# A selective scan whose second group of four states gets its products by rows, on GpSimd and VectorE, and an earlier output projection

## The diff under test

The products of the second group of four states (scans 8 to 15 of a unit) are no longer made token-major and transposed. dt*u is stored to DRAM and read back spread over the rows into `dtu_rep` (eight blocks of 128x512), as dt is already; the four B rows of that group of states are spread with C, in a fifth slot of `c_rep`; and `make_direct` multiplies the two in place, two blocks at a time: two such instructions on GpSimd (blocks 0 to 3, in steps 24 and 28 of the unit before) and two on VectorE (blocks 4 to 7, in steps 4 and 6). These scans read their added term from SBUF. The other three groups have one product in four on VectorE and twelve on ScalarE. All spreading is issued by SyncE. The ring of decays has 11 in place of 12, GpSimd's dt*u stands at step 12 in place of 16, the gate is multiplied in place, the output projection stands at step 18 in place of 21, `end_skip` at 20 in place of 22, the turning of B and dt*u one or two steps earlier. `turn_of` numbers the transposed groups, `c_at` finds a slot of `c_rep`.

```diff
-ON_DVE = ((0,), (0, 1), (0, 1), (0,))
+TURNED = (0, 2, 3)
+DIRECT = 1
+TURNS = len(TURNED) * BLOCKS_OF_32
+ON_DVE = ((0,), (0,), (0,))
 ON_ACT = tuple(tuple((t, part) for t in range(len(on_dve), TB) for part in range(PARTS)) for on_dve in ON_DVE)
-DVE_MADE = tuple(sum(len(on) for on in ON_DVE[:j]) for j in range(QUADS + 1))
-ACT_MADE = tuple(sum(len(on) for on in ON_ACT[:j]) for j in range(QUADS + 1))
-DVE_STEPS = ((), (0,), (), (1,), (), (), (), ())
-ACT_STEPS = (((0,), (1, 2), (3, 4), (5, 6), (7, 8), (9, 10), (11,), ()),
-             ((0,), (1,), (2,), (3,), (4, 5, 6, 7), (), (), ()),
-             ((0,), (1, 2), (3,), (4, 5), (6,), (7,), (), ()),
-             ((0,), (1, 2), (3, 4), (5, 6), (7, 8), (9, 10), (11,), ()))
+DVE_MADE = tuple(sum(len(on) for on in ON_DVE[:p]) for p in range(len(TURNED) + 1))
+ACT_MADE = tuple(sum(len(on) for on in ON_ACT[:p]) for p in range(len(TURNED) + 1))
+DVE_STEPS = {25: (0, 0), 1: (1, 0), 15: (2, 0)}
+ACT_STEPS = {24: (0, (0,)), 25: (0, (1, 2)), 26: (0, (3, 4)), 27: (0, (5, 6)), 28: (0, (7, 8)), 29: (0, (9, 10)),
+             30: (0, (11,)),
+             0: (1, (0,)), 1: (1, (1,)), 2: (1, (2,)), 3: (1, (3,)), 4: (1, (4, 5, 6, 7)), 6: (1, (8,)), 7: (1, (9,)),
+             8: (1, (10,)), 10: (1, (11,)),
+             14: (2, (0, 1)), 15: (2, (2,)), 16: (2, (3, 4)), 17: (2, (5,)), 18: (2, (6, 7)), 19: (2, (8,)),
+             20: (2, (9, 10)), 21: (2, (11,))}
+POOL_DIRECT_AT = (24, 28)
+DVE_DIRECT_AT = (4, 6)
...
 SKIP_AT = (11, 15)
-SPREAD_AT = (12, 13, 14, 15)
-TURN_B_AT = 22
-TURN_DTU_AT = (22, 23)
-KEEP_B_AT = 23
-COPY_AT = (23, 24)
+TURN_B_AT = 20
+TURN_DTU_AT = (21, 22)
+KEEP_B_AT = 21
+COPY_AT = (22, 23)
+OUT_AT = 18
+END_AT = 20
 ORDER_AT = 25
 HISTORY_AT = 10
-MAKE_DTU_AT = 16
-DECAYS = 12
+MAKE_DTU_AT = 12
+DECAYS = 11
...
+        dtu_rep = s.sb("dtu_rep", [C, BLOCKS_OF_32, NT])
+        c_rep = s.sb("c_rep", [C, 2 * QUADS + 1, NT])
         carry = s.sb("carry", [C, 2, GROUPS])
-        y = s.sb("y", [C, 2, NT])
...
+            def store_c(U):
+                if U:
+                    sp.wait_ge(front_step, STEPS * U + 6)
+                    for part in range(PARTS):
+                        sp.wait_ge(c_loaded[part], 16 * U)
+                else:
+                    sp.wait_ge(first_act, 5)
+                sp.dma_start(c_dram, x_dbl[STATES - PARTS:2 * STATES + PARTS]).then_inc(c_stored, 16)
+            def spread_c(U):
+                if U >= 2:
+                    sp.wait_ge(weighed, GROUPS * U)
+                if U:
+                    sp.wait_ge(direct_pool, 2 * U)
+                    sp.wait_ge(direct_dve, 2 * U)
+                sp.wait_ge(c_stored, 16 * U + 16)
+                first = 1 - U % 2
+                for part in range(PARTS):
+                    src = c_dram.rearrange("(j n) t -> n j t", n=PARTS)[part:part + 1, first:first + QUADS + 1]
+                    sp.dma_start(c_rep[32 * part:32 * (part + 1), QUADS * (U % 2):QUADS * (U % 2) + QUADS + 1],
+                                 src.to_broadcast([32, QUADS + 1, NT])).then_inc(c_loaded[part], 16)
+            def store_dt(U):
                 sp.wait_ge(dt_ready, 2 * (U + 1))
                 sp.dma_start(dt_dram.rearrange("(h c) t -> c h t", h=2), dt[:]).then_inc(dt_stored, 16)
+            def spread_dt(U, g):
                 sp.wait_ge(dt_stored, 16 * U + 16)
+                blocks = slice(HALF_BLOCKS * g, HALF_BLOCKS * (g + 1))
+                G = 2 * U + g
+                if G >= DT_GROUPS:
+                    last_unit, last_half = divmod(G - DT_GROUPS, 2)
+                    sp.wait_ge(decayed, GROUPS * (last_unit + 1) - BLOCKS_OF_32 + HALF_BLOCKS * (last_half + 1))
+                for part in range(PARTS):
+                    sp.dma_start(dt_rep[32 * part:32 * (part + 1), G % DT_GROUPS],
+                                 dt_dram.rearrange("(k c) t -> c k t", c=32)[:, blocks]).then_inc(
+                        dt_loaded[g][part], 16)
+            def store_dtu(U):
+                sp.wait_ge(dtu_ready, U + 1)
+                if U == 0:
+                    sp.wait_ge(first_dve, 1)
                 for g in range(2):
                     for part in range(PARTS):
+                        if U:
+                            sp.wait_ge(dtu_loaded[g][part], 16 * U)
+                sp.dma_start(dtu_dram.rearrange("(h c) t -> c h t", h=2), dtu[:]).then_inc(dtu_stored, 16)
+            def spread_dtu(U, g):
+                sp.wait_ge(dtu_stored, 16 * U + 16)
+                blocks = slice(HALF_BLOCKS * g, HALF_BLOCKS * (g + 1))
+                if U:
+                    sp.wait_ge(scanned, GROUPS * (U - 1) + 8 + BLOCKS_OF_32 * DIRECT + HALF_BLOCKS * (g + 1))
+                for part in range(PARTS):
+                    sp.dma_start(dtu_rep[32 * part:32 * (part + 1), blocks],
+                                 dtu_dram.rearrange("(k c) t -> c k t", c=32)[:, blocks]).then_inc(
+                        dtu_loaded[g][part], 16)
+            for U in range(UNITS):
+                store_c(U)
+                store_dt(U)
+                spread_dt(U, 0)
+                spread_c(U)
+                store_dtu(U)
+                spread_dt(U, 1)
+                for g in range(2):
+                    spread_dtu(U, g)
...
             def make_inject(U, n):
-                j, k = n // BLOCKS_OF_32, n % BLOCKS_OF_32
+                g = turn_of(n)
+                p, k = g // BLOCKS_OF_32, g % BLOCKS_OF_32
+                turn = TURNS * U + g
                 if k == 0:
-                    pe.wait_ge(prod_dve, DVE_MADE[QUADS] * U + DVE_MADE[j + 1])
-                    pe.wait_ge(prod_act, ACT_MADE[QUADS] * U + ACT_MADE[j + 1])
-                pe.wait_ge(scanned, GROUPS * U + n + 6)
+                    pe.wait_ge(prod_dve, DVE_MADE[-1] * U + DVE_MADE[p + 1])
+                    pe.wait_ge(prod_act, ACT_MADE[-1] * U + ACT_MADE[p + 1])
+                if turn >= 3:
+                    pe.wait_ge(scanned, turned_at(turn - 3) + 9)
                 for t in range(TB):
-                    mm = nc.tensor.transpose(inject[:, (GROUPS * U + n) % 3, C * t:C * (t + 1)],
-                                             prod[:, j % 2, t, k].rearrange("p n c -> p (n c)"), consts["ident"][:])
+                    mm = nc.tensor.transpose(inject[:, turn % 3, C * t:C * (t + 1)],
+                                             prod[:, (len(TURNED) * U + p) % 2, t, k].rearrange("p n c -> p (n c)"),
+                                             consts["ident"][:])
                 mm.then_inc(injected, 1)
...
-                nc.tensor.matmul(front[:, 0], w["out"][:, 0], y[:, 0], start=True, stop=False)
-                nc.tensor.matmul(front[:, 0], w["out"][:, 1], y[:, 1], start=False,
+                nc.tensor.matmul(front[:, 0], w["out"][:, 0], gate[:, (U - 1) % 3, 0], start=True, stop=False)
+                nc.tensor.matmul(front[:, 0], w["out"][:, 1], gate[:, (U - 1) % 3, 1], start=False,
...
                         if n < GROUPS - 2:
-                            make_inject(U, n + 2)
+                            if (n + 2) // BLOCKS_OF_32 != DIRECT:
+                                make_inject(U, n + 2)
...
-                        if n == 21:
+                        if n == OUT_AT:
...
-                        act.wait_ge(gated, V - 1)
+                        act.wait_ge(out_ready, V + 1)
...
+            def make_direct(U, pair):
+                for part in range(PARTS):
+                    dve.wait_ge(dtu_loaded[1][part], 16 * U + 16)
+                    dve.wait_ge(c_loaded[part], 16 * U + 16)
+                at = dtu_rep[:, HALF_BLOCKS + 2 * pair:HALF_BLOCKS + 2 * pair + 2]
+                nc.vector.tensor_tensor(at, at, c_rep[:, QUADS].unsqueeze(1).to_broadcast([C, 2, NT]),
+                                        ALU.mult).then_inc(direct_dve, 1)
             def scan(U, n, v):
                 b, k = n // PARTS, n % PARTS
@@ -815,16 +878,22 @@
                 if k == 0:
                     dve.wait_ge(carried, BATCHES * U + b + 1)
                 dve.wait_ge(decayed, GROUPS * U + (n + 1))
-                dve.wait_ge(injected, GROUPS * U + (16 + n + 1))
-                nc.vector.tensor_tensor_scan(h[:, state_at(U, n)], decay[:, (GROUPS * U + n) % DECAYS],
-                                             inject[:, (GROUPS * U + n) % 3],
+                if n // BLOCKS_OF_32 == DIRECT:
+                    block = n % BLOCKS_OF_32
+                    ready = direct_pool if block < HALF_BLOCKS else direct_dve
+                    dve.wait_ge(ready, 2 * U + block % HALF_BLOCKS // 2 + 1)
+                    added = dtu_rep[:, block]
+                else:
+                    dve.wait_ge(injected, TURNS * U + (16 + turn_of(n) + 1))
+                    added = inject[:, (TURNS * U + turn_of(n)) % 3]
+                nc.vector.tensor_tensor_scan(h[:, state_at(U, n)], decay[:, (GROUPS * U + n) % DECAYS], added,
```

(117 more changed lines are left out.)

26 lines of the change are left out of this document (3 added, 23 removed).

## The program it belongs to

```python
def _mamba(x, W_in, conv_w, conv_b, W_x, W_dt, b_dt, A_log, D_skip, W_out):
    ...
    u = jax.nn.silu((xc + conv_b[:, None]).transpose(0, 2, 1))
    x_dbl = u @ W_x.T
    dt = jax.nn.softplus(x_dbl[..., :dt_rank] @ W_dt.T + b_dt)
    Bs = x_dbl[..., dt_rank:dt_rank + D_STATE]
    Cs = x_dbl[..., dt_rank + D_STATE:]
    A = -jnp.exp(A_log)

    def step(h, inp):
        dt_t, B_t, C_t, u_t = inp
        dA = jnp.exp(dt_t[..., None] * A)
        h = dA * h + (dt_t * u_t)[..., None] * B_t[:, None, :]
        return (h, jnp.einsum('bdn,bn->bd', h, C_t))
    ...
    y = ys.transpose(1, 0, 2) + u * D_skip
    return y * jax.nn.silu(z) @ W_out.T
```

## Baseline

| quantity | value |
|---|---|
| time, median of 3 runs | 2048.02 us (2022.05 to 2054.2) |
| the profiled execution's own time | 2048.23 us |
| its span on the slowest core (core 5); all cores | 2046.4 us; 2013.2 to 2046.4 us |
| mean granted TensorE clock, core 5; core 0 | 0.947; 0.964 |
| busy over the whole span | PE 1785.1, VectorE 1379.3, ScalarE 1016.4, GpSimd 745.4 us |
| busy in the 100 us from 600 to 700 us | PE 88.01, VectorE 92.11, ScalarE 93.39, GpSimd 80.18 us |
| DMA share and rate in the same 100 us | 0.30, 72 GB/s |
| DVE scans, L819 | 512, 621.3 us busy, 39.1 us idle before them |

### One profiled run, no edit

The page is one execution under the profiler, slowest core; times in us unless marked ns, Lnnn a source line. Parts: engine busy times, 40 slices in busy tenths (PEclk is TensorE's granted clock), DMA queues, the critical chain, the costliest instruction groups (busy, mean ns, idle before and its releaser), DMA issues. The chain is left out here.

```text
span 2046.4 us, 63070 instructions; the slowest of 8 cores (2013.2 to 2046.4 us)
## 1 busy us (share of the span) xinstructions
PE 1785.1 (87%) x27784; PEld 1155.4 (56%) x27784; DVE 1379.3 (67%) x2500; ACT 1016.4 (50%) x1652; POOL 745.4 (36%) x442
## 2 busy tenths in 40 slices
PE   6788888888888888778986989989999889999995
PEld 3444444444444444334475888878888556666663
DVE  3799999899999999957747454455566444445552
ACT  3899999999999999630121000060000233333441
POOL 0587878787878787702125000000022000000000
PEclk9899999999999999898987999999999978889998
DMA  3533333323333323030031020020000431233133
GB/s 85 120 79 73 76 71 77 74 73 76 74 75 73 73 73 73 1 117 0 0 111 43 4 70 4 4 49 4 4 4 4 120 112 41 59 80 87 47 74 80
DMA packets 81720, 121.01 MB, mean 59 GB/s; under 512 B 18596, under 2 KB 45348, under 8 KB 80293
## 3 DMA queue, kind: packets, MB, share of 16 engines
q1 hardware_dynamic: 59586, 85.73, 16.0%
q10 hardware_dynamic: 21859, 31.24, 6.3%
HBM read 95.96 MB, written 20.97 MB: 57 GB/s over the span
## 5 line engine op out<-in xcount | busy, mean ns | idle before, releaser
L819 DVE TENSOR_TENSOR_SCAN mamba_h<-mamba_decay,mamba_carry,mamba_inject 128x512 f32<-128x512 f32 x512 | 621.3, 1263 | 39.1 <-PE mamba_inject L499 39.1
L925 POOL TENSOR_TENSOR mamba_h<-mamba_h,mamba_c_rep 128x2048 f32<-128x2048 f32 x127 | 577.9, 4550 | 18.9 <-POOL mamba_carry L916 2.7
L1688 PE MATMUL sweep_bank<-sweep_state,sweep_taps 128*128 128x60 bf16 (+4 forms) x13500 | 441.1, 193 | 58.4 <-DVE sweep_state L1783 25.5
L1688 PEld LDWEIGHTS sweep_bank<-sweep_state,sweep_taps 128*128 128x128 bf16 x13500 | 410.5, 98 | 89.6 <-DVE sweep_state L1783 68.0
L499 PEld LDWEIGHTS mamba_inject<-sb_ident,mamba_prod 128*128 128x128 f32 x2048 | 239.7, 144 | 329.9 <-DVE mamba_h L819 177.5
L499 PE MATMUL mamba_inject<-sb_ident,mamba_prod 128*128 128x128 f32 x2048 | 316.7, 284 | 106.8 <-DVE mamba_h L819 70.7
L714 ACT ACTIVATE mamba_decay<-mamba_dt_rep,sb_a_log 128x512 f32<-128x512 f32 x504 | 349.6, 712 | 6.3 <-ACT mamba_x_dbl L665 6.0
L704 ACT ACTIVATE mamba_prod<-mamba_dtu_t,mamba_b_t 128x256 f32<-128x256 f32 x632 | 291.3, 497 | 7.1 <-PE mamba_inject L499 5.8
L2233 PE MATMUL spectral_product_bank<-spectral_x,sb_matrices 128*32 128x256 f32 x4096 | 282.1, 404 | 0.8 <-DVE spectral_x L2415 0.8
L1783 DVE SCALAR_TENSOR_TENSOR sweep_state<-sweep_bank,wide 128x64 bf16<-128x64 f32 x250 | 60.1, 240 | 223.4 <-PE sweep_bank L1688 223.4
L2233 PEld LDWEIGHTS spectral_product_bank<-spectral_x,sb_matrices 128*32 128x32 f32 x4096 | 123.6, 116 | 71.4 <-issue 10.9
(11 more groups left out here) (299 smaller groups left out, 2070.5 us busy)
## 6 DMA issues: line engine op xcount, KB each, us to landing
mamba_dt_rep<-dt_kept SPq DMA_DIRECT2D x128, 256.0 KB, 5.1
mamba_c_rep<-c_kept ACTq DMA_DIRECT2D x60, 256.0 KB, 4.6
dt_kept<-mamba_dt SPq DMA_DIRECT2D x16, 512.0 KB, 5.6
sweep_table<-in_forward SPq DMA_DIRECT2D x2, 3072.0 KB, 13.6
fwd<-in_forward ACTq DMA_DIRECT2D x16, 384.0 KB, 4.2
spectral_inv<-in_backward SPq DMA_DIRECT2D x16, 384.0 KB, 3.7
sweep_raw<-in_m_all SPq DMA_DIRECT2D x4, 1024.0 KB, 10.9
uhat<-products SPq DMA_DIRECT2D x3, 1024.0 KB, 9.6
```

The costliest lines, as they stand in the source:

```text
L819: nc.vector.tensor_tensor_scan(h[:, state_at(U, n)], decay[:, (GROUPS * U + n) % DECAYS], inject[:, (GROUPS * U + n) % 3], carry[:, v, n:n ...
L925: nc.gpsimd.tensor_tensor(h[:, at:at + PARTS], h[:, at:at + PARTS], c_rep[:, U % 2, j].unsqueeze(1).to_broadcast([C, PARTS, NT]), ALU.mult ...
L1688: mm = nc.tensor.matmul(out[:, low:high], taps[:, k % 2, q, j], state[:, slot, part, j + low:j + high], start=False, stop=(part == 2 and j ...
```

## Expected

With VectorE, ScalarE and GpSimd all nearly full, the sum of work on each engine was taken to count. Savings less GpSimd's cost took a unit from 50.5 to about 48.5 us, 32 us over 16 units: 2016 us, range 1988 to 2048.

## Measured

Run time went up by 9.3%.

The kernel with the change took 2230.61 us (median of 4 runs, 2213.54 to 2235.14), the kernel before 2045.5 us beside it. The ratio is 1.0931, with a 95% interval of 1.0814 to 1.1049: about 9% slower, where 2016 us had been forecast.

A forecast was written before the change was run, and what follows sets the result against it.

The forecast's parts named there:

- VectorE saves about 1.2 us a unit: Scan stage, VectorE: three products of 1.20 us go and two in-place ones of the same 1024 elements come, saving about 1.2 us.
- GpSimd nearly full, and late weighings cost 1 to 1.5 us a unit: Scan stage, GpSimd: some 42 us a unit becomes nearly 47; late weighings delay adding up and gate, costing 1 to 1.5 us.
- GpSimd sets the pace: Scan stage, rival: GpSimd with its waits for dt*u takes over 51.5 us a unit, time about 2065 us; no separate chance.
- The wait for the output projection mostly goes: Scan stage: the 3.47 us wait, in one unit of two, mostly goes with the earlier projection, saving 1.5 us per unit.
- A quarter of the scans' waits for transposes go, 0.5 to 1 us a unit: Scan stage, VectorE: scans wait 3.9 us in two units for transposes; a quarter of those go, 0.5 to 1 us.
- The extra DMA is hidden: Scan stage: the spread dt*u adds 2 MB of DMA per unit, beside a share of 0.30, taken to be hidden.
- Net 2 us a unit, 32 us: Scan stage of 16 units: a unit falls from 50.5 to about 48.5 us, 2 us x 16 = 32 us.
- The four products taken off ScalarE: Scan stage, ScalarE: loses four products of 0.50 us and its DMA issues, 2 to 3 us, so it doesn't stop the gain.

## Afterwards

### Why the prediction was wrong

**The main cause, not foreseen.** The change made VectorE's scans 8 to 15 of each unit, and two multiplications, read two tensors from SBUF, while GpSimd is busy 82 to 88% of the time. Such a VectorE instruction and GpSimd's instructions of this loop exclude each other: whichever comes second waits until the first is done. This is called the lock below. The 128 scans took 2645 ns in place of 1264, and 48 of them, 3.3 to 5.5 us long, carry all of that. VectorE's scans cost 177 us more in all and the multiplications 86, with a wait of 14 in it; less 93 us of saved products and waits, this makes 171 of the 174 us by which the scan stage grew. Reading that one operand from PSUM, with everything else left in place, brought the scans to 1252 ns and the kernel from 9.3% slower than before to 1.7%; doing the same for the two multiplications (2251 to 1198 ns) brought it to 1.0027 of the kernel before; that is the kernel without the lock. Putting two SBUF inputs into the same scans of the old kernel, with no other change, made it 4.6% slower.

The Trainium skill's page "SBUF — State Buffer", section "SBUF: two separate sides", states this rule: VectorE with two SBUF inputs and a GpSimd instruction that reads SBUF contend for a shared port pair, which is an exclusive lock for a whole instruction, and the other "fully blocks". The traces agree: a multiplication that began 2.47 us before the end of a weighing took 3.56 us and ended 1.09 us after it, while scans with one PSUM input ran beside the same weighing at 1.2 us each.

**"VectorE saves about 1.2 us a unit": this step failed.** It priced the new in-place multiplications by the old products of 1.20 us, which read one operand from PSUM, and it didn't price the scans at all, because their count and size stayed. The old rows held nothing of the kind in the loop: no VectorE instruction there had two tensor inputs in SBUF. Products did fall by 57.5 us, but the multiplications took 72.0, and the scans 177.3 more.

**"GpSimd nearly full, and late weighings cost 1 to 1.5 us a unit"; and as the way to the other side, "GpSimd sets the pace".** Not the cause. The sum was also too high: eight weighings, their copies of 0.19 us and one dt*u make 40.3 us a unit and not "some 42", and 45 with the two products, not 47. Without the lock GpSimd was busy 534.0 us in 600, 45.2 a unit of 50.8. With GpSimd's added products cut from 1024 elements per partition to 2, the kernel was still 8.3% slower than before. GpSimd was one side of a lock, not short of time; in the kernel after it still stood 122.7 us waiting for scans.

**"The wait for the output projection mostly goes": right.** It fell from 28.2 to 12.8 us in the kernel after, and without the lock from 19.5 to 0.1 us in 600 us.

**"A quarter of the scans' waits for transposes go, 0.5 to 1 us a unit": this held only with the lock.** There they fell from 39.1 to 19.3 us over the stage, beside scans that had become longer. Without the lock the scans' waits rose from 25.0 to 56.9 us in 600.

**"The extra DMA is hidden": not without the lock.** In the kernel after, VectorE waited for the spread dt*u once, 14.0 us in the first unit, and ScalarE never for the spread dt. Without the lock GpSimd waited 50.0 us in 600 for the spread dt*u, yet a quarter of the bytes, which cut this to 15.3, left the time at 0.9998 of the kernel before. But with the full spread ScalarE also waited 13.2 us in 600 for the spread dt, where the kernel before had no such wait, and the long waits of VectorE at the head of a unit stood right behind it.

**"Net 2 us a unit, 32 us": this would not have come even without the lock.** There VectorE was busy 541.1 us in 600 us against 552.3, and 19.4 us of waiting for the output projection were saved, 30.6 us together; but the waits before its scans rose from 25.0 to 56.9, +31.9. Both kernels made 378 scans in those 600 us, 50.8 us a unit. The saving turned into a wait at the head of a unit, where the traces show the chain ScalarE's last product, transposes, scan. The four products taken off ScalarE were to keep it out of the way, but the twelve products of the next unit's first group still had to be made in steps 24 to 30, before its first scan, and VectorE only reached that point sooner. That this chain sets the pace is read from the traces; no run shortened it, so it is argued and not shown. Two things that lengthen it weren't taken apart either: the wait for the spread dt just named, and TensorE's granted clock, 0.90 in those 600 us against 0.98 before, with 292 ns a transpose against 281.

### What to carry to other kernels

Before moving an operand, look at where the instruction's other inputs lie and what GpSimd does at that time: a VectorE instruction that goes from one PSUM input to two SBUF inputs keeps its size and its count, and can still cost twice as much. Where GpSimd is busy most of the time, keep one input of every VectorE instruction in PSUM, or keep the two engines apart in time. And time taken off the fullest engine is only gained if what it then waits for comes sooner too.

### What the runs showed of the hardware beyond that

A median can hide a lock: the 95 scans with two SBUF inputs between 200 and 900 us had a median of 1255 ns and a mean of 2630, with single ones up to 5494 ns. The lock lengthens the rows of both engines and leaves no idle time in VectorE's (0.0 before these scans), so it reads as work: VectorE was 95 to 97% busy in every 100 us of the stage from 100 to 1000 us, and the kernel was slower.

How much the lock costs depends on how many instructions meet the other engine: the same eight scans cost 1.38 us more each in the changed kernel, where three of the eight met a GpSimd instruction on average, and 0.85 us in the old kernel with two SBUF inputs, where two did. There two products and the gate with a PSUM operand stood among them; that this made the difference is likely, not shown.

TensorE had less to do per microsecond in the longer loop (73.6 us busy in the 100 us from 400 to 500, against 88.2), and its granted clock there was 0.84 in place of 0.97, so a larger part of that stretch ran at the lower of its two levels, 1.2 GHz.

The rest of the kernel behind the scan stage took nearly the same: 2225.9 - 1055.5 = 1170 us after, 2046.4 - 881.2 = 1165 us before.
